# Queries of a linear-attention mixing: products of features formed in turned layout from overlapping rows in DRAM

**Profiler page.** How to read it: one execution, slowest core, us unless ns; L and a number is a source line. 1 busy time by engine, 2 the same in 40 slices (tenths; PEclk the granted TensorE clock), 3 DMA queues, 4 the chain that set the end, 5 groups by cost and what they waited for, 6 DMA issues and landing times. The chain is left out here.

```text
span 4806.9 us, 65239 instructions
## 1 busy us (share of the span) xinstructions
PE 3445.5 (72%) x17517; PEld 2481.8 (52%) x17518; DVE 2348.9 (49%) x4019; ACT 1564.0 (33%) x3561; POOL 1647.3 (34%) x1605
## 2 busy tenths in 40 slices
PE   5877777779997879999957566666545666642893
PEld 2466656338885657777736444444443444431562
DVE  3587777863442212222159855555474333342333
ACT  1344444113332212222227444444202343421231
POOL 1277777000000100000000177777205777744003
PEclk9999999889998989999975588888756777765996
DMA  3366666110002000000014333333163333343113
GB/s 111 131 186 183 179 182 180 56 30 7 11 0 75 0 1 1 1 0 0 0 51 151 106 92 91 91 88 89 58 210 99 94 94 94 92 141 122 56 57 102
DMA packets 196345, 397.95 MB, mean 83 GB/s; under 512 B 35865, under 2 KB 96520, under 8 KB 196232
## 3 DMA queue, kind: packets, MB, share of 16 engines
q0 software_dynamic: 83840, 248.54, 18.0%
q1 hardware_dynamic: 112424, 148.40, 9.5%
HBM read 348.42 MB, written 48.79 MB: 83 GB/s over the span
## 5 line engine op out<-in xcount | busy, mean ns | idle before, releaser
L498 POOL DMA_INDIRECT sums_rows<-z_table,sums_index x896 | 948.2, 1058 | 308.3 <-issue 262.2
L557 PE MATMUL sums_p_sum<-sums_weighted,sums_hot 128*128 128x260 f32 (+1 forms) x1792 | 610.2, 500 | 474.9 <-DVE sums_weighted L2123 429.1
L557 PEld LDWEIGHTS sums_p_sum<-sums_weighted,sums_hot 128*128 128x128 f32 x1792 | 431.5, 250 | 640.4 <-issue 537.0
L2123 DVE TENSOR_TENSOR sums_weighted<-sums_rows,second_odds 128x1024 f32<-128x1024 f32 x224 | 274.5, 1225 | 501.3 <-DMA sums_rows<-z_table,sums_index 349.0
L498 POOL DMA_INDIRECT attend_first_rows<-kv_table,attend_first_index x448 | 466.1, 1040 | 153.9 <-issue 130.9
L546 PE MATMUL attend_first_p_look<-first_node,attend_first_hotT 128*128 x904 | 240.0, 412 | 146.3 <-DVE attend_first_product L656 145.8
L510 ACT ACTIVATE sums_distance<-kept_lane,edges_rel 128x128 f32<-128x128 f32 x904 | 288.4, 389 | 2.6 <-PEq L123 1.7
L546 PEld LDWEIGHTS attend_first_p_look<-first_node,attend_first_hotT 128*128 128x128 f32 x904 | 173.1, 201 | 209.8 <-issue 188.2
L1361 ACT ACTIVATE experts_act<-experts_pW,experts_offset,experts_scale 128x640 f32<-128x640 f32 x160 | 141.4, 884 | 409.2 <-PE experts_pW L1408 409.2
L2010 PE MATMUL odds_banks<-odds_es_parts,odds_hots 128*128 128x100 bf16 (+1 forms) x2688 | 187.6, 234 | 119.4 <-DVE odds_hots L1858 63.8
L1323 DVE SCALAR_TENSOR_TENSOR experts_y<-experts_pS,experts_gate,experts_y 128x256 f32<-128x256 f32 x200 | 96.8, 484 | 347.9 <-PE experts_pS L1432 347.9
(11 more groups left out here) (413 smaller groups left out, 6181.9 us busy)
## 6 DMA issues: line engine op xcount, KB each, us to landing
odds_cast<-rows_dram SPq DMA_DIRECT2D x224, 256.0 KB, 3.5
sums_rows<-z_table,sums_index POOLq DMA_INDIRECT x896, 2.8
mix_qkv<-project_first_outs SPq DMA_DIRECT2D x25, 384.0 KB, 2.5
slots<-route_zeros SPq DMA_DIRECT2D x60, 128.0 KB, 1.7
slot_experts_rows<-slots SPq DMA_DIRECT2D x60, 128.0 KB
results<-slot_experts_y SPq DMA_DIRECT2D x58, 128.0 KB
attend_first_rows<-kv_table,attend_first_index POOLq DMA_INDIRECT x448, 3.7
kv_table<-project_first_outs SPq DMA_DIRECT2D x25, 256.0 KB, 2.0
```

The costliest lines, as they stand in the source:

```text
L498: pool.indirect_dma_start(t.rows[:, u, m, :], None, table, bass.IndirectOffsetOnAxis(ap=t.index[:, half, at:at + 1], axis=0)).then_inc(s.r ...
L557: ins = pe.matmul(t.p_sum[:, u % 2 * BP + m, 0:width], t.hot[:, u % DEEP, c, :], t.weighted[:, u % 2, c, 0:width], start=n == 0, stop=n == ...
L2123: dv.tensor_tensor(t.weighted[:, u % 2, :, 0:C].rearrange("p m (h d) -> p m h d", h=H), t.rows[:, u, :, :].rearrange("p m (h d) -> p m h d ...
```

**Starting point.**

- median of 3: 4797.75 us (4787.97 to 4804.65)
- profiled execution, its own time: 4808.65 us
- its span in the trace: 4806.9 us
- TensorE busy (matmul): 3445.5 us, 72%
- VectorE, ScalarE, GpSimd busy: 2348.9, 1564.0, 1647.3 us
- moved by DMA: 397.95 MB, mean 83 GB/s
- first and last start of writes to or reads from `pH` in `mix_queries`: 1043.2 and 1470.9 us

**Computes.**

```python
qkv = (xn @ Wqkv.T + bqkv)                      # split into q, k, v; heads of D = 32
scale = D ** 0.25
qn = normalize(q * scale) * (scale * temperature)
kn = normalize(k) * scale
v1 = concat([ones, v]); vN = v1 / N
kv_mod = einsum('bhni,bhnj,bhne->bhije', kn, kn, vN)
kv     = einsum('bhnd,bhne->bhde', kn, vN)
vsum   = sum(vN, over nodes)
y = 0.5 * einsum('bhni,bhnj,bhije->bhne', qn, qn, kv_mod) \
    + scale**2 * einsum('bhnd,bhde->bhne', qn, kv) + scale**4 * vsum
y = y[..., 1:] / y[..., :1]
out = y.reshape(N, 256) @ Wproj.T + bproj       # added to x
```

**Change tried.**

`mix_queries` is written anew; loops are now unrolled. A group of 640 nodes is the unit. Its queries are transposed once (10 transposes), copied to SBUF (`qT`) and stored in DRAM (`turned_q`) with each head's 32 channel rows written twice in succession. From there, for each head, one transfer loads the 32 rows four times over (`one`), and four load four successive shifts each (`many`): 128 partitions of overlapping rows. VectorE multiplies three of the four blocks and GpSimd the fourth. The 17th shift (`spun`, for all heads of a group at once), the 32 channels and the ones form `rest`. The heads' loads alternate between the queues of SyncE and ScalarE, in a ring of four heads. Two heads at a time are multiplied with `k.mixed`, which now has 64 columns per head: 32 numerators, and the denominator's column repeated 32 times. ScalarE copies results out of PSUM, and VectorE inverts the repeated denominators of four heads at once.

```diff
+                        dv.tensor_scalar(into[:, :, 0:D0], found[:, :, 1:VW], weight, None, ALU.mult)
+                        ins = dv.tensor_scalar(into[:, :, D0:2 * D0], found[:, :, 0:1].broadcast_to([hi - lo, H0, D0]),
                                                weight, None, ALU.mult)
...
+HEAD = 2 * D0
+RING = 4
+LOADS_Q = 7
...
+        def spots(h, first, repeat, stride, g):
+            return bass.AP(tensor=rows.tensor, offset=rows.offset + (h * HEAD + first) * ROWS + g * GN,
+                           ap=[[stride * ROWS, repeat], [ROWS, D0], [1, GN]])
+        def unit_load(eng, g, h):
+            n, u = g * H0 + h, h % RING
+            lanes = slice(h % 4 * D0, (h % 4 + 1) * D0)
+            after(eng, pair_done, n // 2 - 1)
+            eng.dma_start(one[:, u, :], spots(h, 0, 4, 0, g)).then_inc(unit_in[u], 16)
+            for c in range(4):
+                eng.dma_start(many[:, u, c, :], spots(h, 4 * c, 4, 1, g)).then_inc(unit_in[u], 16)
+            eng.dma_start(rest[D0:2 * D0, u, :], qT[lanes, g % 2, h // 4, :]).then_inc(unit_in[u], 16)
+            eng.wait_ge(spun_ready, g + 1)
+            eng.dma_start(rest[0:D0, u, :], spun[lanes, g % 2, h // 4, :]).then_inc(unit_in[u], 16)
...
+                def spin_load(g):                                        # SyncE
+                    sp.wait_ge(stored, STORES * (g + 1))
+                    after(sp, pair_done, 4 * (g - 1))
...
+                for g in range(NG):
+                    for h in range(0, H0, 2):
+                        unit_load(sp, g, h)
+                        if h == 4 and g + 1 < NG:
+                            spin_load(g + 1)
...
+                        pool.tensor_tensor(many[:, u, 3, :], many[:, u, 3, :], one[:, u, :], ALU.mult).then_inc(last_ready, 1)
...
+                def feature(u, g, h):                                    # VectorE
+                    dv.wait_ge(unit_in[u], 16 * LOADS_Q * (2 * g + h // RING + 1))
+                    dv.tensor_tensor(many[:, u, 0:3, :], many[:, u, 0:3, :], spread(one[:, u, :], 1, 3), ALU.mult).then_inc(most_ready, 1)
+                def divide(n):
+                    g, c = n // 2, n % 2
+                    dv.wait_ge(out_ready, 2 * n + 2)
+                    dv.reciprocal(den[:, c, :], den[:, c, :]).then_inc(recip_ready, 1)
+                    dv.wait_ge(recip_ready, n + 1)
+                    dv.tensor_tensor(yT[:, g % 2, c, :], yT[:, g % 2, c, :], den[:, c, :], ALU.mult).then_inc(yT_ready, 1)
...
+                for g in range(NG):
+                    for h in range(H0):
+                        feature(h % RING, g, h)
+                        if h == 0 and g + 1 < NG:
+                            scale(g + 1)
+                        if h == 1 and g > 0:
+                            divide(2 * g - 1)
+                        if h == 5:
+                            divide(2 * g)
+                        if h == 6 and g + 1 < NG:
+                            spin(g + 1)
+                        if h >= 3 and g > 0:
+                            add((g - 1) * GT + h - 3, h - 3)
...
+                for g in range(NG):                                      # ScalarE
+                    for m in range(4):
+                        if m == 0 and g > 0:
+                            ac.wait_ge(stored, STORES * (g + 1))
+                        unit_load(ac, g, 2 * m + 1)
+                        if g > 0 or m > 0:
+                            out(4 * g + m - 1)
+                        if m == 1 and g + 1 < NG:
+                            keep(g + 1)
...
+                def pair(n, m):                                          # TensorE
+                    pe.wait_ge(most_ready, 2 * n + 2)
+                    pe.wait_ge(last_ready, 2 * n + 2)
+                    after(pe, out_ready, n - 1)
+                    for half in range(2):
+                        cols = slice(half * HALF, (half + 1) * HALF)
+                        for c in range(FCH):
+                            for h in (2 * m, 2 * m + 1):
+                                u, lanes = h % RING, slice(h % 2 * HEAD, (h % 2 + 1) * HEAD)
+                                if c < FCH - 1:
+                                    ins = pe.matmul(pH[m % 2][lanes, half, 0:HALF], k.mixed[:, c, h * HEAD:(h + 1) * HEAD],
+                                                    many[:, u, c, cols], start=c == 0, stop=False)
...
```

More of the change, by code:

```diff
@@ L787, in _ @@
                     for lo, hi, weight in parts:
-                        ins = dv.tensor_scalar(k.mixed[lo:hi, c, :].rearrange("p (h d) -> p h d", h=H0),
-                                               turn[c % 2][lo:hi, :].rearrange("p (h d) -> p h d", h=H0)[:, :, 0:VW],
+                        into = k.mixed[lo:hi, c, :].rearrange("p (h d) -> p h d", h=H0)
+                        found = turn[c % 2][lo:hi, :].rearrange("p (h d) -> p h d", h=H0)
+                        dv.tensor_scalar(into[:, :, 0:D0], found[:, :, 1:VW], weight, None, ALU.mult)
+                        ins = dv.tensor_scalar(into[:, :, D0:2 * D0], found[:, :, 0:1].broadcast_to([hi - lo, H0, D0]),
                                                weight, None, ALU.mult)
@@ L820, in _ @@
                     ins.then_inc(turned, 1)
+HEAD = 2 * D0
+RING = 4
+LOADS_Q = 7
 def mix_queries(nc, k, a):
+    HALF = GN // 2
+    QUADS = 2 * NG
+    STORES = KC * 4 * 2 * 16
     with ExitStack() as ctx:
         sb, ps, sem = scope(nc, ctx, "mix_queries")
[L827 to L832, removed]
@@ L833, in mix_queries @@
-        y = sb("y", [P, 2, C])
-        yT = sb("yT", [P, KC, P])
+        q = sb("q", [P, 2, GT, C])
+        qT = sb("qT", [P, 2, KC, GN])
+        spun = sb("spun", [P, 2, KC, GN])
+        one = sb("one", [P, RING, GN])
+        many = sb("many", [P, RING, 4, GN])
+        rest = sb("rest", [FLAST, RING, GN])
+        den = sb("den", [P, KC, GN])
+        yT = sb("yT", [P, 2, KC, GN])
         w = sb("w", [P, KC, C])
         bias = sb("bias", [P, C])
-        part = sb("part", [P, 2, C])
-        pT = [ps(f"pT{i}", [P, 4, P]) for i in range(2)]
@@ L840, in mix_queries @@
[L840 to L844, removed]
-        pO = [ps(f"pO{i}", [P, C]) for i in range(2)]
[L846 to L853, removed]
+        part = sb("part", [P, 1, C])
+        pT = [ps(f"pT{i}", [P, KC, P]) for i in range(2)]
+        pH = [ps(f"pH{i}", [P, 2, 512]) for i in range(2)]
+        pO = [ps(f"pO{i}", [P, C]) for i in range(2)]
@@ new lines, in mix_queries @@
+        loaded, scaled, turned, kept = sem("loaded"), sem("scaled"), sem("turned"), sem("kept")
+        q_in = [sem(f"q_in{u}") for u in range(2)]
+        stored, consts = sem("stored"), sem("consts")
+        unit_in = [sem(f"unit_in{u}") for u in range(RING)]
+        most_ready, last_ready, pair_done = sem("most_ready"), sem("last_ready"), sem("pair_done")
+        spun_in, spun_ready, out_ready, recip_ready, yT_ready = sem("spun_in"), sem("spun_ready"), sem("out_ready"), sem("recip_ready"), sem("yT_ready")
@@ new lines, in mix_queries @@
+        projected, part_ready, done = sem("projected"), sem("part_ready"), sem("done")
+        rows = k.turned_q
+        def spots(h, first, repeat, stride, g):
[11 more added lines that the diff above has]
+            eng.dma_start(rest[0:D0, u, :], spun[lanes, g % 2, h // 4, :]).then_inc(unit_in[u], 16)
@@ L857, in _ @@
             def _(sp):
+                def spin_load(g):
+                    sp.wait_ge(stored, STORES * (g + 1))
+                    after(sp, pair_done, 4 * (g - 1))
+                    for c in range(KC):
+                        for r in range(4):
+                            h = 4 * c + r
+                            sp.dma_start(spun[r * D0:(r + 1) * D0, g % 2, c, :],
+                                         rows[h * HEAD + D0 // 2:h * HEAD + D0 // 2 + D0, g * GN:(g + 1) * GN]).then_inc(spun_in, 16)
                 for n in range(KC):
@@ L860, in _ @@
                 sp.dma_start(bias[:, :], a["b_mixproj"].partition_broadcast(P)).then_inc(loaded, 16)
[L862 to L867, removed]
+                spin_load(0)
+                for g in range(NG):
[3 more added lines that the diff above has]
+                            spin_load(g + 1)
@@ L869, in _ @@
             @block.gpsimd
             def _(pool):
-                pool.memset(zeros[:, :], 0.0).then_inc(zeroed, 1)
-                for u in range(3):
-                    pool.memset(phi[:, u, :, FEAT - 1:FEAT], 1.0).then_inc(consts, 1)
+                pool.memset(rest[2 * D0:FLAST, :, :], 1.0).then_inc(consts, 1)
+                for g in range(NG):
+                    for h in range(H0):
+                        u = h % RING
+                        pool.wait_ge(unit_in[u], 16 * LOADS_Q * (2 * g + h // RING + 1))
+                        pool.tensor_tensor(many[:, u, 3, :], many[:, u, 3, :], one[:, u, :], ALU.mult).then_inc(last_ready, 1)
@@ L875, in _ @@
             @block.vector
             def _(dv):
```

(157 more changed lines are left out.)

**Effect.** The edit cost 6.8% of the run time.

The changed kernel takes 5128.47 us, the median of 4 runs (5121.02 to 5130.35), against 4801.2 us of the kernel before in the same comparison: ratio 1.0682, 95% interval 1.0662 to 1.0702, slower by 327 us. The profiled execution has a span of 5128.6 us at a mean granted clock of 0.788.

The account below looks back on a forecast made before the run. TensorE would no longer bound the query stage; loads, products and matmuls in a ring of two pairs would. 280 us of pairs plus 45 and 40 gave 365 us against 430, about 65 less: 4732 us, between 4670 and 4815.

Parts of the forecast that it names:

- That TensorE bounds the stage before, and would bound it no more: Stage of the first mixing's queries: TensorE sets the pace before; its work falls from some 425 to about 210 us.
- The 8.7 us for a pair: TensorE's matmuls for two heads in the query stage: 400 matmuls of 320 columns at 433 ns, 173 us over 20 pairs.
- The bytes: Query stage: 1.8 MB per head and group, 72 MB in all, about 85 MB with stores and other loads.
- The rate of the transfers: Query stage's loads move at the weight loads' 337 GB/s: 252 us in all, 12.6 us a pair of heads.
- The strongest way to the other side: Query stage's overlapping rows arrive at 200 GB/s, TensorE loses clock, a pair takes 22 us: 4825 us; chance of slower 0.17.
- The rest of the sum, once the engines are used: Query stage's remaining terms: pairs at 14 us, waits and lower clock, beginning and end; 365 us against 430.
- 280 us of pairs at 14 us: Query stage: 20 pairs of heads, some 28 us per two pairs because only two pairs fit the ring.
- 40 us of waits at group changes and of a lower clock: Query stage: 40 us added for waits when the group changes and for a granted clock below full.
- 45 us of beginning and end: Query stage: 45 us for the first transposes, stores and reloads and the last division and projection.
- 28 us had been forecast: Query stage, per two pairs: about 13 us transfer, two VectorE products of about 2.1 us, sometimes a reciprocal's delay, 8.7 us matmuls.

**Why the prediction was wrong.**

**The main cause.** The kernel became 327 us slower (ratio 1.068) because each load of shifted rows ran on about a quarter of the DMA engines. Its access pattern had the four shifts as the slowest dimension and the 32 rows below it. While only these loads ran, the DMA share was 0.26 and the rate 100 GB/s. With the 32 rows made the slowest dimension, for the same rows and bytes in as many transfers, share and rate over 100 us were 0.77 and 242 GB/s, against 0.37 and 125, and the kernel took 4761.8 us instead of 5128.5. With the old order kept but one block of 32 rows to a transfer it took 4806.7 us, so it is the dimension and not the order of reading. The packets show the same: four or five in flight during 85% of the time in the changed kernel, and 12 to 18 during 72% with the 32 rows slowest, at 104 and 102 ns a packet in the median.

The Trainium skill has a rule for this in "DMA: Bandwidth & Descriptors", section "Why a DMA increments its semaphore by 16 and not by 1": a copy issued from SyncE or ScalarE runs on the largest number of engines up to 16 that divides the slowest dimension of both its patterns. The traces agree: 4 of 16 is 0.25, and the share was 0.26.

**That TensorE bounds the stage before, and would bound it no more.** Right. TensorE was busy for 98 of 100 us before and for 29 after. Its matmuls in the stage fell to 171 us (136.0 and 35.2) beside 40 us of transposes and projections, where about 210 in all had been forecast. That the sums agree is partly luck. The 8.7 us for a pair took 433 ns, the mean of one record of another stage, for a whole matmul, where the trace has two overlapping records for each of the 400. In the pair that starts at 1211.3 us, after 26 us without a matmul, the first half took 5.4 us at a granted clock of 0.50 (1.2 GHz) and the second 2.9 us at 1.00 (2.4 GHz): 8.3 us together. At full clock throughout it would by estimate be twice 2.9, 5.8 us; the lower clock brought it up to the forecast.

**The bytes.** Right: 85 MB were forecast, and 87.4 MB were moved between 1040 and 1810 us, some of the next stage's weights among them.

**The rate of the transfers.** This is the step that failed. The prediction let all new loads run at 337 GB/s, read from a stretch in which another stage's weights were loaded at a DMA share of 1.03, so 252 us for 85 MB and 12.6 us a pair of heads. It carried over a rate that belongs to transfers which use all engines, and did not look at the shape of the new ones. At 100 GB/s the 3.6 MB of a pair take 36 us, and a pair took 35.3 us where 14 had been forecast: 21 us too little, 20 times, is more than the whole miss.

**The strongest way to the other side.** Named half right. It was that the overlapping rows arrive at only 200 GB/s, that TensorE, waiting, loses its clock, and that the time is 4825 us. The transfers were the slow part, twice as slow as that, and the granted clock fell to 0.60. But overlap was not the reason: with four blocks of distinct rows in the same shape the kernel took 5122.8 us, at the same 0.37 of share. And the clock did not set the time. In the pair above its lower level cost about 2.5 us (5.4 less 2.9) of 35, and with the 32 rows slowest the clock was still 0.73 when the kernel had become faster than before.

**The rest of the sum, once the engines are used.** Somewhat too small. The forecast's stage of 365 us held 280 us of pairs at 14 us, 40 us of waits at group changes and of a lower clock, and 45 us of beginning and end. With the 32 rows as the slowest dimension the stage took 389 us, from its first scaling at 1043 us to the next stage's first load at 1432 us, and the kernel gained 40 us and not 65. A pair took 17.4 us there with all waits, where the forecast comes to 16 us with its 40 us of waits spread over 20 pairs. The sustained rate was 242 GB/s and not 337, with no transfer under way during 16% of the time.

Between a place coming free in the ring of four heads and the end of the matmuls of the pair that takes it, 28 us had been forecast. In that kernel's trace it was 27.7 to 31.7 us for the first two pairs of a group and for all of the last group, but 37.0 to 43.3 us for the last two pairs of each group that another follows. There ScalarE issued its loads for the third pair only 13.1 to 14.1 us after the place was free, behind its copies and the 16 stores of the next group's queries, while SyncE issued at once (start and duration in us):

```profile
1231.16 0.57 SPq L874 DMA_DIRECT2D mix_queries_one<-turned_q  x1
1236.66 7.55 ACTq L978 DMA_DIRECT2D turned_q<-mix_queries_qT  x16
1244.73 0.62 ACTq L874 DMA_DIRECT2D mix_queries_one<-turned_q  x1
```

VectorE's additions, which stood ahead of its next products, looked like the reason, with 84 us of idle time; issued two heads later they left a pair at 17.15 us and the time at 4757.9 us. There SyncE's queue still waited 150 us for places in the ring. Neither a deeper ring nor another order of ScalarE's issues was tried, so which of them would give the rest back stays open.

**What to carry to other kernels.**

Before a measured DMA rate is put into a sum, look at the slowest dimension of the new transfers: loads with 4 there moved 100 GB/s on a quarter of the engines, and the stage ran at 242 GB/s when the same bytes were loaded with 32 there. A rate that stays flat at a low DMA share, while the engines that use the data wait, points to the shape of the transfers and not to memory; share and rate are read together, since the rate worked out for a full share (385 GB/s here) tells whether the busy engines are slow. When a wait in the order of an engine is taken away, look where the idle time goes before counting it as a gain: when VectorE's additions were issued later, its wait before them fell from 84 to 7 us, its wait for transfers rose by 61 us, and the kernel's time stayed.

**What the runs showed of the hardware that was not expected.**

Loads on a quarter of the engines also hold the engine that issues them. An issue of a 320 KB load took 6.2 us in the median on ScalarE's queue, and 0.63 us with the 32 rows as the slowest dimension; ScalarE's copies of results waited 555 us in the changed kernel for no other engine, behind its own issues, and 51 us with the 32 rows slowest.

When GpSimd's and VectorE's products run at once, the one that starts second takes longer. GpSimd's product of 640 elements took between 1.53 and 3.51 us, 3.50 us in the median of the changed kernel, in which it mostly starts 0.05 us after VectorE's product of 2.16 us; that product keeps its 2.16 us. VectorE's scaling that follows, still beside GpSimd's, took 2.82 us, and 1.49 us alone. The Trainium skill's page "SBUF — State Buffer", section "SBUF: two separate sides", says that the two share a pair of ports, which one instruction holds while the other waits; 1.53 and 2.16 make 3.69 us, so these durations are near to that. VectorE's reciprocal took 4.15 us beside GpSimd's product as well as alone.

The DMA engines' share and rate do not rise together: divided out to a full share, they give 385 GB/s with only the loads on a quarter of the engines, 314 (242 / 0.77) with the 32 rows slowest in 320 KB transfers, and 245 (213 / 0.87) with 80 KB a transfer. In the last a packet of a 2,560-byte row took 162 ns in the median, in the other two 104 and 102 ns.
